# The elu of a dense first layer, split differently between ScalarE and VectorE

### Which function is being tuned?

```
msg = concatenate([x[row], edge_attr], axis=1)
h = elu(msg @ W1a + b1a) @ W1b + b1b
agg = segment_sum(h, col) / max(counts, 1)
z = concatenate([x, agg], axis=1)
out = elu(z @ W2a + b2a) @ W2b + b2b
x = layernorm(x + out)
```

### Which lines change?

ScalarE makes, for each half, the exponential and the rectified line `relu(x + b)`, both from PSUM. VectorE computes `min(exp, 1) + relu` for both halves in one operation, which is elu + 1. The one is taken off again ahead of time: the second bias is lessened by the column sums of `W2b`, made once at the start. TensorE's PSUM banks are now free once the rectified line is made, and the output product waits for one signal per group.

```diff
--- before.py
+++ after.py
@@ -219,6 +219,7 @@
         Wf = sb("Wf", [P, 2, HID])
         b0 = sb("b0", [P, 10])
         b2b_bc = sb("b2b_bc", [P, J, D])
+        b2b_less = sb("b2b_less", [P, J, D])
         WL1 = sb("WL1", [P, D])
         Wp = sb("Wp", [P, D])
         bp = sb("bp", [P, 1])
@@ -434,12 +435,15 @@
 
                 dve.wait_ge(wf_p, 1)
                 nc.vector.tensor_tensor(b0[:, 6:8], b0[:, 4:6], B[0][:, 0:2], ADD).then_inc(floats, 1)
+                for j in range(J):
+                    last = nc.vector.tensor_tensor(b2b_less[:, j, :], b2b_bc[:, j, :], H[1][0][:, 0:D], SUB)
+                last.then_inc(floats, 1)
                 dve.wait_ge(tpe, 3)
                 nc.vector.tensor_copy(me[:, :, 0:3].rearrange("p t f -> p f t"), ef[:, 0:3, :]).then_inc(floats, 1)
                 nc.vector.tensor_copy(ix[:, IX_SRC, :], ef[:, 0, :]).then_inc(floats, 1)
                 nc.vector.tensor_copy(ix[:, IX_DST, :], ef[:, 1, :]).then_inc(floats, 1)
                 nc.vector.memset(inv_e[:, :], 1.0).then_inc(floats, 1)
-                dve.wait_ge(floats, 6)
+                dve.wait_ge(floats, 7)
 
             @block.tensor
             def _(pe):
@@ -459,6 +463,8 @@
                             for q in range(2):
                                 last = nc.tensor.matmul(B[0][:, c:c + 1], W2a[:, 1 + q, c * P:(c + 1) * P], b0[:, 2 + q:3 + q],
                                                         start=(q == 0), stop=(q == 1))
+                        for c in range(2):
+                            last = nc.tensor.matmul(H[1][0][:, 0:D], ones[:, :], W2b[:, c, :], start=(c == 0), stop=(c == 1))
                         last.then_inc(wf_p, 1)
                     nc.tensor.transpose(PS[f % 2][:, 0:ET], raw_f[0:ET, f, :], ident[0:ET, 0:ET]).then_inc(tp, 1)
 
@@ -466,7 +472,7 @@
 
         ph = Phase()
         (hoth, histd, cum, tot, off, offs, start_, tabs, own_d, has_d, map_d, hot, hotT, looked, counted, based, eqd, radd, base_w, ranked,
-         hidd, expd, tmin, elud, xbd, y1d, r1d, st1d, mvd, epsd, powd, shd, x1d) = ph.sems(33)
+         hidd, reld, elud, xbd, y1d, r1d, st1d, mvd, epsd, powd, shd, x1d) = ph.sems(32)
         tab_st, mv_set, squared, squared_hi, hot_hi = ph.sems(5)
         rows_in, x_in, xt_in, o1 = ph.sems(2), ph.sems(3), ph.sems(4), ph.sems(3)
         noted, stored = gat_a, sca_a
@@ -499,7 +505,7 @@
         HB, OUT0 = [PS[4], PS[5], PS[7]], PS[6]
         xd = [*x2N[0], spare_x]
         xt = [agg[u][:, h, :] for u in range(2) for h in range(2)]
-        hid1 = hid2[0]
+        hid1, above = hid2
         r1, x1, st1 = rN, [*yN, x2N[1][0]], norm_bufs[0][0]
         bias = [b0[:, 4 + h:5 + h] for h in range(2)]
         spans = [slice(j * P, (j + 1) * P) for j in range(J)]
@@ -618,7 +624,7 @@
                 def add_bias(g):
                     after_ring(pool, x_in, g, 16)
                     after(pool, r1d, g - 2)
-                    nc.gpsimd.tensor_tensor(flat(xb[g % 2]), flat(xd[g % 3]), flat(b2b_bc), ADD).then_inc(xbd, 1)
+                    nc.gpsimd.tensor_tensor(flat(xb[g % 2]), flat(xd[g % 3]), flat(b2b_less), ADD).then_inc(xbd, 1)
 
                 def power(g):
                     after(pool, epsd, g)
@@ -686,11 +692,11 @@
                 def hidden(g):
                     after_ring(pe, xt_in, g, 16)
                     for h in range(2):
-                        after(pe, elud, 2 * g + h - 3)
+                        after(pe, reld, 2 * g + h - 3)
                         nc.tensor.matmul(HB[(2 * g + h) % 3][:, :], W2a[:, 0, h * P:(h + 1) * P], xt[g % 4], start=True, stop=True).then_inc(hidd, 1)
 
                 def out0(g):
-                    after(pe, elud, 2 * g + 1)
+                    after(pe, elud, g)
                     after(pe, r1d, g - 1)
                     for j in range(J):
                         for c in range(2):
@@ -707,10 +713,11 @@
             def _(act):
                 def exps(g):
                     after(act, y1d, g - 2)
+                    after(act, elud, g - 2)
                     for h in range(2):
                         after(act, hidd, 2 * g + h)
-                        last = nc.scalar.activation(hid1[g % 2][:, h, :], HB[(2 * g + h) % 3][:, :], ACT.Exp, bias=bias[h])
-                    last.then_inc(expd, 1)
+                        nc.scalar.activation(hid1[g % 2][:, h, :], HB[(2 * g + h) % 3][:, :], ACT.Exp, bias=bias[h])
+                        nc.scalar.activation(above[g % 2][:, h, :], HB[(2 * g + h) % 3][:, :], ACT.Relu, bias=bias[h]).then_inc(reld, 1)
 
                 def scale1(g):
                     q = g % 2
@@ -900,20 +907,14 @@
                     after(dve, powd, g - 2)
                     nc.vector.tensor_scalar(veq[g % 2][:, 0:J], moment(g % 2)[:, :, 1], EPS, None, ADD).then_inc(epsd, 1)
 
-                def elu_low(g):
-                    after(dve, expd, g)
-                    nc.vector.tensor_scalar(hid1[g % 2][:, :, :], hid1[g % 2][:, :, :], 1.0, -1.0, MIN, ADD).then_inc(tmin, 1)
-
-                def elu_high(g):
-                    after(dve, tmin, g)
-                    for h in range(2):
-                        nc.vector.scalar_tensor_tensor(hid1[g % 2][:, h, :], HB[(2 * g + h) % 3][:, :], bias[h], hid1[g % 2][:, h, :], ADD, MAX).then_inc(elud, 1)
+                def elu(g):
+                    after(dve, reld, 2 * g + 1)
+                    nc.vector.scalar_tensor_tensor(hid1[g % 2][:, :, :], hid1[g % 2][:, :, :], 1.0, above[g % 2][:, :, :], MIN, ADD).then_inc(elud, 1)
 
                 def dense(k):
                     staged(k - 4, NG, shift)
-                    staged(k - 1, NG, elu_low)
+                    staged(k - 1, NG, elu)
                     staged(k - 3, NG, residual1)
-                    staged(k - 1, NG, elu_high)
                     staged(k - 3, NG, stats1)
                     staged(k - 3, NG, moments)
                     staged(k - 3, NG, eps)
```

### Where does the old version spend its time?

One profiled execution on the slowest core, in us unless ns is written; L12 is line 12 of the kernel. 1 busy time (PEld: TensorE's weight loads), 2 busy tenths in 40 slices (PEclk: granted clock), 3 DMA queues, 4 the chain that ended last, 5 costly groups with the idle time before them and its releaser, 6 DMA issues. The chain is left out here.

```text
span 4724.8 us, 61755 instructions
## 1 busy us (share of the span) xinstructions
PE 3672.9 (78%) x15177; PEld 2285.1 (48%) x15177; DVE 3389.0 (72%) x10418; ACT 2213.7 (47%) x4450; POOL 3237.4 (69%) x2850
## 2 busy tenths in 40 slices
PE   5677777748888566659997999999688848687975
PEld 3466565534444455534444555555343448564322
DVE  6787787845555577746664888888776669797964
ACT  1366666622333366633335777777222223222742
POOL 1378878757888466657764888888578767452557
PEclk9898988878999777779999999999799979898988
DMA  2344444432333355534542333333333358685863
GB/s 84 98 128 118 119 121 118 125 92 80 89 90 85 104 175 171 177 114 138 152 134 87 126 125 127 129 129 116 102 108 108 95 150 259 164 192 139 279 196 116
DMA packets 463593, 621.21 MB, mean 131 GB/s; under 512 B 71541, under 2 KB 220204, under 8 KB 463308
## 3 DMA queue, kind: packets, MB, share of 16 engines
q1 hardware_dynamic: 402700, 534.09, 36.5%
q0 software_dynamic: 54912, 83.37, 7.9%
q10 hardware_dynamic: 5696, 0.55, 0.1%
HBM read 402.95 MB, written 218.46 MB: 132 GB/s over the span
## 5 line engine op out<-in xcount | busy, mean ns | idle before, releaser
L1180 PE MATMUL ps<-big,Whh 128*128 128x512 f32 x1176 | 540.0, 595 | 34.0 <-DVE big L1198 30.7
L697 PE MATMUL ps<-W2b,hid 128*128 128x128 f32 x1568 | 249.6, 326 | 197.9 <-DVE rN L882 197.9
L1603 PE MATMUL ps<-big,We 128*128 128x512 f32 x800 | 360.5, 604 | 5.3 <-DVE big L1753 4.2
L697 PEld LDWEIGHTS ps<-W2b,hid 128*128 128x128 f32 x1568 | 236.8, 237 | 235.1 <-issue 233.3
L1753 DVE SCALAR_TENSOR_TENSOR big<-r2N,zN 128x512 f32<-128x512 f32 x400 | 254.1, 687 | 126.5 <-ACT zN L1664 122.7
L1180 PEld LDWEIGHTS ps<-big,Whh 128*128 128x128 f32 x1176 | 211.9, 190 | 254.7 <-issue 251.9
L1213 POOL TENSOR_TENSOR big<-big 128x512 f32<-128x512 f32 x196 | 252.0, 1307 | 76.8 <-ACT big L1207 76.8
L712 ACT ACTIVATE hid<-ps,b 128x512 f32<-128x512 f32 x196 | 134.1, 687 | 299.3 <-PE ps L690 289.1
L594 POOL DMA_INDIRECT me<-node_tab,ix x208 | 217.7, 1047 | 72.7 <-issue 53.1
L601 POOL DMA_INDIRECT meta<-me,rank_ix x208 | 213.9, 1028 | 63.1 <-issue 60.6
L1603 PEld LDWEIGHTS ps<-big,We 128*128 128x128 f32 x800 | 153.1, 194 | 191.5 <-issue 185.3
(11 more groups left out here) (398 smaller groups left out, 10941.2 us busy)
## 6 DMA issues: line engine op xcount, KB each, us to landing
xN<-x_tab SPq DMA_DIRECT2D x196, 256.0 KB, 3.0
h_tab<-yN SPq DMA_DIRECT2D x124, 256.0 KB, 2.3
krow<-key_row SPq DMA_DIRECT2D x100, 256.5 KB, 4.3
agg<-in_xt SPq DMA_DIRECT2D x98, 256.0 KB, 3.3
big<-x_tab SPq DMA_DIRECT2D x98, 256.0 KB, 3.0
x_tab<-hid SPq DMA_DIRECT2D x98, 256.0 KB, 3.4
agg<-x_tab SPq DMA_DIRECT2D x98, 256.0 KB, 2.8
x_tab<-zN SPq DMA_DIRECT2D x98, 256.0 KB, 2.0
```

The costliest lines, as they stand in the source:

```text
L697: last = nc.tensor.matmul(OUT0[:, spans[j]], hid1[g % 2][:, c, spans[j]], W2b[:, c, :], start=(c == 0), stop=(c == 1))
L1180: last = nc.tensor.matmul(bank[:, :], Whh[:, l, c * D:(c + 1) * D], h, start=True, stop=not both)
L1603: last = nc.tensor.matmul(MS[:, :], We[:, l * NTYPE + t, :], masked[g % 2][:, t, :], start=(t == 0), stop=(t == NTYPE - 1))
```

### What were the times without the change?

| | us |
|---|---|
| median of three runs | 4730.63 (4729.07 to 4731.0) |
| profiled execution, its own time | 4726.56 |
| its span | 4724.8 |
| TensorE, matmuls busy | 3672.9 |
| VectorE busy | 3389.0 |
| ScalarE busy | 2213.7 |
| GpSimd busy | 3237.4 |

### What was predicted before the run?

VectorE was taken to bound the histogram part; in the ranking, GpSimd nearly sets the pace, with a loop through VectorE, TensorE and ScalarE close behind. Sum: 4731 - 10 + 42 = 4763 us, range 4718 to 4815.

### Did it help?

Run time went up by 1.3%.

| | kernel before | changed kernel |
|---|---|---|
| median, us | 4730.81 (6 runs, 4726.36 to 4734.92) | 4791.04 (6 runs, 4783.17 to 4793.10) |
| ratio | 1 | 1.0126, 95% interval 1.0113 to 1.0139 |
| span of the profiled execution, us | 4724.8 | 4787.4 |

A forecast was written before the change was run, and what follows sets the result against it.

The forecast's parts named there:

- the forecast direction: Whole kernel: slower by over 0.2%, chance 0.69; within 0.2%, 0.11; faster by over 0.2%, 0.20.
- The main cause: Ranking: the loop through residual, TensorE's products, ScalarE's exponentials and elu gets longer; up to 84 us at stake.
- The length of the loop: Ranking: the loop grows by 2.1 us, 1.37 us from ScalarE and 0.7 us from the operation ahead of the residual.
- two activations of 0.687 us: Ranking: ScalarE gains two activations of 0.687 us, lengthening the loop by 1.37 us.
- the operation ahead of the residual: Ranking: VectorE's operation ahead of the residual takes 1.4 us in place of 0.70, adding 0.7 us to the loop.
- The new operation itself: VectorE's one operation on 1024 elements, estimated at 1.4 us from the 512-element one; 0.8 us saved a group.
- the share hidden by GpSimd's pace: Ranking: GpSimd nearly sets the pace and hides perhaps half of the 84 us at stake, leaving 42 us added.
- 40 groups: Ranking: the loop binds in a bit under half of the 88 steps, so up to 40 x 2.1 = 84 us.
- GpSimd's wait for the variance: Ranking: GpSimd waits for VectorE's variance only 24 times, 19.5 us in 660, so it nearly sets the pace.
- The saving in the histogram part: Histogram part: VectorE, busy 69.24 of 70 us, saves 0.8 us in each of 13 groups, 10 us off.

### Why was the prediction right, and where its sizes were off?

The kernel became 60 us slower (4791.04 us against 4730.81) where 32 us were forecast, in the forecast direction and inside the range of 4718 to 4815 us. The cause is a longer loop between the engines in the part that ranks edges: VectorE's next residual stands behind the elu in its list, and with the change both came about 1.5 us later in each step of the loop. The ranking grew by 55.8 us (795.9 against 740.1).

**The main cause was named rightly.** The prediction said that a loop binds the ranking part: VectorE's residual frees a PSUM bank, TensorE makes the output product and the next hidden product, ScalarE the activations, VectorE the elu, and the next residual stands behind that elu in VectorE's list. The change puts more into this loop. Four runs show it, each measured beside the kernel before on its own chip. With the residual put ahead of the elu in the changed kernel, and no work removed, it took 4696.5 us, 27 us less than the kernel before (4723.5). With two unused activations added to the kernel before, ahead of the signal for which VectorE waits, it took 1.0089 times as long. With the same two behind the signal it took 1.0014 times as long, with the same work on ScalarE. And with the residual put ahead of its elu the kernel before took 4694.7 us against 4723.6, so the loop had bound it too. The Trainium skill, page "PSUM — Partial Sum Buffer", section "Engine vs sequencer instructions", says that the queues of VectorE, ScalarE and GpSimd are strictly first in, first out. The trace agrees: VectorE stood idle for 5.34 us at the elu, with a residual behind it whose output product had ended 4.3 us before the elu began.

One rival is left to the traces: the new elu reads two SBUF tiles while GpSimd works, and the engines might hold each other up. In the changed kernel no elu took over 1.27 us and no biased input on GpSimd over 1.31 us (1.40 before), so nothing of the kind is seen there.

**The two parts add up.** VectorE's rearranged elu alone (the changed kernel without its two rectified lines, which its result then lacks) cost 0.42%, and ScalarE's two activations in the loop 0.89%, each give or take 0.2%. Together that is 1.31%, and the whole change measured 1.26% (1.13 to 1.39). So close a sum is partly luck.

**The length of the loop was over-sized.** 2.1 us a group were forecast: two activations of 0.687 us, and 0.7 us for the operation ahead of the residual. The time from the first activation to the next residual measured 3.60 us in place of 2.13, in one step of each kernel's timeline, so 1.5 us in all. Successive activations start 0.57 to 0.59 us apart, so four end 0.94 us later than two did (2.43 us against 1.49), and not 1.37. The residual starts 1.14 us after the elu in place of 0.61 after the shorter operation, which is 0.53 us more. The new operation itself, on 1024 elements, had been estimated at 1.4 us and took 1.22. The Trainium skill, page "VectorE: DVE Perf Modes", section "The TRN2 errata", has a formula for the 32-bit addition of two tensors, checked there at 512 and 2048 elements; an estimate by it for 1024 elements is 1224 ns. The trace agrees, with 1224 ns as the median of 98 of these operations, though they take a minimum ahead of the addition.

**The step that failed is the share hidden by GpSimd's pace.** The prediction took 40 groups in which the loop binds, at most 84 us as at stake in the ranking, and let GpSimd hide half, so 42 us. The ranking grew by 55.8 us. The 40 groups came from no row, but are about right: over the ranking VectorE waited for the activations ahead of 41 of 77 elus before, and of 48 after. At 1.5 us each, an estimate from these rows, 60 to 70 us were at stake. So GpSimd hid little, and the two errors partly cancelled. The prediction looked at GpSimd's wait for the variance only (19.5 us in the window it read). It left out that GpSimd also waits for a residual, as each biased input may be written only once the residual two groups earlier has read the buffer. Over the ranking that wait went from 10.9 to 90.6 us, and the one for the variance from 27.9 to 9.2. GpSimd had little time to spare (586.7 us busy of 741, and about 107 us for issuing transfers), so nearly each microsecond that it waits more lengthens the stage: 61.0 us more waiting, 3.4 us less busy, and 55.8 us more time.

**The saving in the histogram part was over-sized.** 10 us were forecast from 13 groups, since VectorE was 99% busy there. The part became 3.5 us shorter, although VectorE's elu there takes 14.6 us in place of 23.6, for some 12 groups. With the residual ahead of the elu, the same part of the changed kernel was 7.9 us shorter. So most of the saving seems real, but only with the other order of steps. VectorE's waits for the histogram matmuls rose from 0.8 to 3.5 us; the rest of what holds the saving up was not taken apart.

**The stretch between the histogram and the ranking was not in the sum.** It holds dense steps too and became 8.6 us longer (104.8 us against 96.2). With the residual first it went to 94.0 us, so it is put down to the same loop, which is read from that one run.

**What stays open.** The granted clock of TensorE over the ranking fell from 0.89 to 0.86 of 2.4 GHz. That is a mean over stretches at either level: in one step of the changed kernel it was 0.50, which is 1.2 GHz, from 657 to 661 us, and 1.00, which is 2.4, from 662.6 to 667. The same 2,720 matmuls took 579.3 us in place of 557.6. Some of the 56 us may come through slower matmuls inside the loop, up to 22 us by these rows. No run separates that from the longer loop, to which the drop is tied: it is at 0.87 with either part of the change alone and 0.88 with the residual first.

**The new split itself.** With the residual ahead of the elu, both kernels ended alike, 0.9938 and 0.9935 of the kernel before. In single profiles, from two chips, the new split had the shorter histogram part (115.8 us against 124.8) and the longer ranking (731.0 against 717.6), so it helps where VectorE is full and seems to cost where GpSimd is. In that ranking GpSimd's own work took longer with the new split, 606.4 us against 589.3, above all the transfers that fetch edges (1167 ns each against 1069). Why was not tested. The medians show no difference.

### What carries over to other kernels?

In a software pipeline, write down for each engine the order of its steps and look for a ring: a step that another engine waits for, standing behind a step that waits for that engine's later work. Moving work from a busy engine to one with time to spare can cost time if it lengthens such a ring; here the order of two steps was worth 29 us in the kernel before and about 89 us in the changed one (1.0126 against 0.9938 of the kernel before), and the new split of the work nothing that could be measured. For an engine that seems to have time to spare, add up busy time, issue time and every kind of wait over the stage. GpSimd, at 79% busy, waited for VectorE only 39 us of 740.

### What did the runs show of the hardware that was not expected?

VectorE's part of the elu of a group, 1024 elements a partition, took 1.22 us as one operation from SBUF, the rectified line being ready, against 2 x 0.74 + 0.70 us as three operations, two of them from PSUM: 0.96 us less a group. An exponential from PSUM and a rectified line that alternate on ScalarE are listed at 687 ns each, as two exponentials in a row were, so the alternation added nothing. Each began 0.57 to 0.59 us after the one before it, so the listed durations of a row of them overlap and their sum is too long: 2.43 us for four, not 2.75. The 16 matmuls of an output product took 3.75 us at the lower clock (granted 0.50), after TensorE had stood idle for 4.84 us, and 1.95 us at the upper one (granted 1.00), the latter in the changed kernel with the residual first. So the loop's own waiting and slow matmuls inside the loop were seen together, which doesn't show which comes of which.
